# A two-layer sequence kernel: fewer setup stages, and one copy moved from VectorE to ScalarE

## The chip, the cores and the metric

The kernel runs on one core of one Trainium2 chip. The metric is the device time of one execution in microseconds (us). TensorE (PE), VectorE (DVE), ScalarE (ACT) and GpSimd (POOL) each run their own instruction list in order and meet only at semaphores; SyncE (SP) issues the DMAs.

## The reference, cut to what matters

Input: x of 2 items (b) x 1024 tokens x 256 features. Four parts in sequence, each added to x and followed by a layer norm:

```
x = norm(x + mamba(x))      # projection; 4-tap causal conv + silu over 640 channels;
                            # dt = softplus(x@Wdt + bias); dA = -exp(A_log)*dt; chunked scan, 8 heads
x = norm(x + bitffn(x))     # ternary weights
x = norm(x + delta(x))      # 16 heads (h); each: q, k, v0, v1 = silu(conv4(x @ W_h))
                            #   beta = sigmoid(x@Wb); g = -exp(A_log)*softplus(x@Wa + dt_bias)
                            #   gated delta rule: per chunk a unit lower triangular inverse and a state
x = norm(x + ffn(x))
```

## The kernel before, in words

Channels or tokens lie on the 128 partitions; a chunk is 128 tokens, so there are NC = 8 chunks to an item. The program is a row of stages. `stage` (line 61) opens a block in which every engine gets its list and closes it with a barrier of all engines (line 67): nothing of a stage starts before everything of the one before has ended.

**Start.** `constants` (line 82) is a stage of its own: POOL draws masks, PE and DVE turn one of them. A second stage loads x with one DMA (line 2114). A third, at the head of `mamba` (from line 1007), loads the projection weight, the output weight, the taps, biases, head scalars and norm weight (lines 1010 to 1018), and ACT and DVE form -exp(A_log) once all eight have landed (line 1031).

**Convolution.** `projected_conv` (line 602) takes 12 groups: 8 of 128 channels (4 for each item) and 4 of 64 channels. For a group PE makes 1024 columns (line 617) into one of four pairs of PSUM banks, ACT copies them twice (raw, line 634; scaled by the last tap, line 638), DVE adds the other three taps one behind the other (line 659), and ACT puts silu over the result (line 626) after it has copied the next group.

**Step sizes.** `mamba_scalars` (line 677) is the next stage. PE makes 32 products of a 128x128 weight with 8 columns, which the trace shows as 64 matmuls (line 686); DVE and ACT make softplus in five short instructions (ACT with the functions Abs, Exp and Ln); PE sums along the chunk with three masks (line 691); ACT takes three exponentials (line 720). Then `ssm` begins.

**Delta setup.** `delta` begins with a stage (lines 2022 to 2063) that issues five loads and eight stores of a small unit matrix (`seed`). ACT waits for all loads (line 2041). Then `delta_scalars` (line 1084) runs once for each item as a stage of its own: PE products with `w_ba` (line 1097), softplus and sigmoid in DVE and ACT instructions of 128x256, PE sums (lines 1103, 1106), the exponentials, and at last 16 DMAs from SP that store rows to DRAM (line 1162) and that the stage waits for. A last stage lets POOL clear tiles (line 2085).

**Delta steps.** `steps` (line 1219) is one stage with a list of 35 steps written out by hand, 30 of which do everything: scan item b of a head (chunks c = 0 to 7), `follow` (prepare the next item's V, keys, decays and triangular inverse), `conv` (the convolution of the one after) and `past` (project the output of the step before). PE's order is fixed. Small results go through two spare PSUM banks in turn: `take` (line 1401) makes PE wait until the reader of the use before last has emptied the bank. The order of use around the change is z1, vt0, vt1, z2, vt2, vt3, z3: zN is the gate of chunk N, read by ACT (line 1672), and vt0 to vt3 are transposed V, read by `move_v` on DVE (line 1847 on, instruction at 1852), two 128x256 multiplications by a column for each vt. So z2 waits for the move of vt0, vt2 for the move of vt1.

DVE's list in chunk 1 of a step is: `take_keys` (line 1867), the transposition of the blocks for the inverse (1921), move of vt0, tap (1823), `next_state` (1879), move of vt1, `gate_y` (1890), tap. In chunk 2: `take_keys`, tap, move of vt2, eight `weigh` (1831), `next_state`, move of vt3, `gate_y`. PE starts the first product of the next conv group (line 1415) when the last tap is done. ACT's list in chunks 1 and 2 is: `scale_news` (1680, 1683; it frees the scan's next matmuls), in chunk 1 the square of q (1735), then the gate of the next chunk (1672). POOL solves the triangular inverse by 62 short instructions (1364, 1368) and DVE transposes the result (1947).

Of the kernel before, what the change touches and what calls it, by code (L numbers as in the profile page):

```python
# [18 lines left out]
F32 = mybir.dt.float32  # L19
# [62 lines left out]
def constants(nc, k, banks):  # L82
    with stage(nc, "zeroed", "selected", "blocks_drawn", "below_ready", "below_copied") as (
            block, zeroed, selected, blocks_drawn, below_ready, below_copied):
        @block.gpsimd
        def _(pool):
            pool.memset(k.ident[:, :], 0.0)
            pool.memset(k.identb[:, :], 0.0)
            pool.memset(k.ones[:, :], 1.0)
            pool.memset(k.mean_of[:, :], 1.0 / D)  # L90
            pool.memset(k.upto[:, :], 1.0)
            pool.memset(k.after[:, :], 1.0)
            pool.memset(k.far[:, :], 0.0)
            pool.memset(k.block_of[:, :], 1.0)
            pool.memset(k.block_after[:, :], 1.0)
            pool.memset(k.eps5[:, :], 1e-5)
            pool.memset(k.eps6[:, :], 1e-6).then_inc(zeroed, 1)
            pool.wait_ge(zeroed, 1)
            sel = pool.affine_select
            for m in (k.ident, k.identb):  # L100
                sel(out=m[:, :], in_=m[:, :], compare_op=ALU.not_equal, fill=1.0, base=0,
                    pattern=[[-1, P]], channel_multiplier=1)

            sel(out=k.upto[:, :], in_=k.upto[:, :], compare_op=ALU.is_ge, fill=0.0, base=0,
                pattern=[[1, P]], channel_multiplier=-1)

            sel(out=k.after[:, :], in_=k.after[:, :], compare_op=ALU.is_gt, fill=0.0, base=0,
                pattern=[[-1, P]], channel_multiplier=1)

            sel(out=k.far[:, :], in_=k.far[:, :], compare_op=ALU.is_ge, fill=FAR, base=0,  # L110
                pattern=[[0, 4], [1, P]], channel_multiplier=-1)

            sel(out=k.block_after[:, :], in_=k.block_after[:, :], compare_op=ALU.is_ge, fill=0.0,
                base=-BL, pattern=[[1, P]], channel_multiplier=-BL)
            sel(out=k.block_of[:, :], in_=k.block_of[:, :], compare_op=ALU.is_ge, fill=0.0,
                base=0, pattern=[[1, P]], channel_multiplier=-BL).then_inc(selected, 1)
            pool.wait_ge(selected, 1)
            sel(out=k.block_of[:, :], in_=k.block_of[:, :], compare_op=ALU.is_ge, fill=0.0,
                base=BL - 1, pattern=[[-1, P]], channel_multiplier=BL).then_inc(blocks_drawn, 1)

        @block.tensor
        def _(pe):
            pe.wait_ge(blocks_drawn, 1)
            pe.matmul(banks[0][:, 0:P], k.block_of[:, :], k.block_after[:, :], start=True,
                      stop=True).then_inc(below_ready, 1)

        @block.vector
        def _(dve):
            dve.wait_ge(below_ready, 1)
            dve.tensor_copy(k.later_block[:, :], banks[0][:, 0:P])  # L130
            dve.tensor_copy(k.after_r[:, :], k.after[:, :])
# [468 lines left out]


def projected_conv(nc, pairs, raw, steps, plain=()):

    S, T = len(steps), len(steps) + len(plain)
    with stage(nc, "product", "evacuated", "tapped", "ready", "chained") as (
            block, product, evacuated, tapped, ready, chained):
        @block.tensor
        def _(pe):  # L610
            for s, (w, cols, *_) in enumerate([*steps, *plain]):
                m = w.shape[2]
                if s >= 4:
                    pe.wait_ge(evacuated, s - 3)
                for j in range(L // W):
                    for c in range(KT):
                        mm = pe.matmul(pairs[s % 4][0:m, j * W:(j + 1) * W], w[:, c, :],
                                       cols[:, c, j * W:(j + 1) * W], start=c == 0, stop=c == KT - 1)
                mm.then_inc(product, 1)

        @block.scalar
        def _(act):
            def silu(s):
                act.wait_ge(tapped, s + 1)
                out = steps[s][4]
                act.activation(out, out, ACT.Silu).then_inc(ready, 1)

            for s, (w, cols, taps, bias, out) in enumerate(steps):
                m = w.shape[2]
# [3 lines left out]
                src = pairs[s % 4][0:m, :]  # L633
                act.activation(raw[0:m, s % 2, TAPS - 1:], src, ACT.Copy)
                if bias is None:
                    act.activation(out, src, ACT.Copy, scale=taps[:, TAPS - 1:TAPS]).then_inc(evacuated, 1)
                else:
                    act.activation(out, src, ACT.Identity, scale=taps[:, TAPS - 1:TAPS],
                                   bias=bias).then_inc(evacuated, 1)
                if s >= 1:  # L640
                    silu(s - 1)
            for s in range(S, T):
                act.wait_ge(product, s + 1)
                act.activation(plain[s - S][2], pairs[s % 4][:, :], ACT.Silu).then_inc(evacuated, 1)
                if s == S:
                    silu(S - 1)
            if S == T:
                silu(S - 1)

        @block.vector  # L650
        def _(dve):
            n = 0
            for s, (w, cols, taps, bias, out) in enumerate(steps):
                m = w.shape[2]
                dve.wait_ge(evacuated, s + 1)
                for j in range(TAPS - 1):
                    if j:
                        dve.wait_ge(chained, n)
                    ins = dve.scalar_tensor_tensor(out=out, in0=raw[0:m, s % 2, j:j + L],
                                                   scalar=taps[:, j:j + 1], in1=out,  # L660
# [6 lines left out]


DT, UPTO_M, AFTER_M, ALL_M, LOGD_M = range(5)


def mamba_scalars(nc, k, banks, t, x):


    both = lambda ap: ap.rearrange("p (c b h) -> p c b h", b=B, h=MH)
    bias = t.per_head[:, 0, :].unsqueeze(1).unsqueeze(1).to_broadcast([P, NC, B, MH])
    rate = t.nega[:, :].unsqueeze(1).unsqueeze(1).to_broadcast([P, NC, B, MH])
    with stage(nc, "projected", "moved", "softened", "step", "sums_ready") as (
            block, projected, moved, softened, step, sums_ready):
        @block.tensor  # L680
        def _(pe):
            for c in range(NC):
                for b in range(B):
                    for kt in range(KT):
                        u = (c * B + b) * MH
                        mm = pe.matmul(banks[0][:, u:u + MH], x[:, kt, b * L + c * C:b * L + (c + 1) * C],
                                       t.w[:, kt, MIN - MH:], start=kt == 0, stop=kt == KT - 1)
            mm.then_inc(projected, 1)
            pe.wait_ge(step, 3)
            for j, m in enumerate((k.upto, k.after, k.ones)):  # L690
                mm = pe.matmul(banks[1 + j][:, 0:NC * B * MH], m[:, :],
                               t.u[:, 2, :, :, :].rearrange("p c b h -> p (c b h)"), start=True, stop=True)
            mm.then_inc(sums_ready, 1)

        @block.vector
        def _(dve):
            dve.wait_ge(projected, 1)
            dve.tensor_tensor(t.u[:, 0, :, :, :], both(banks[0][:, 0:NC * B * MH]), bias, ALU.add).then_inc(moved, 1)
            dve.wait_ge(moved, 1)

            dve.tensor_scalar(t.u[:, 2, :, :, :], t.u[:, 0, :, :, :], 0.0, None, ALU.max).then_inc(step, 1)
            dve.wait_ge(step, 1)
            dve.wait_ge(softened, 3)
            dve.tensor_tensor(t.all[:, :, :, DT, :], t.u[:, 2, :, :, :], t.u[:, 1, :, :, :], ALU.add).then_inc(step, 1)
            dve.wait_ge(step, 2)
            dve.tensor_tensor(t.u[:, 2, :, :, :], t.all[:, :, :, DT, :], rate, ALU.mult).then_inc(step, 1)
            dve.wait_ge(step, 3)
            dve.tensor_copy(t.all[:, :, :, LOGD_M, :], t.u[:, 2, :, :, :])

        @block.scalar  # L710
        def _(act):
            act.wait_ge(moved, 1)
# [6 lines left out]
            for j in range(3):  # L719
                act.activation(t.all[:, :, :, UPTO_M + j, :], both(banks[1 + j][:, 0:NC * B * MH]), ACT.Exp)  # L720
# [1470 lines left out]
```

## Time and profile before

| | |
|---|---|
| median of 3 runs | 2956.75 us (2954.98 to 2958.12) |
| the profiled execution | 2961.55 us, span 2959.5 us |
| busy share of PE, DVE, ACT, POOL | 89%, 65%, 47%, 55% |
| mean granted TensorE clock | 0.955 |
| delta steps | from 497.9 us; 30 full steps, each 68.0 us |

Times in the views are counted from the first instruction of the span. A busy PE is not PE at its peak, since ends of matmuls are modelled and overlap.

### The profile page before, as it was taken

What the parts mean: (1) busy time and instruction counts of PE and PEld (TensorE: products, weight loads), DVE (VectorE), ACT (ScalarE), POOL (GpSimd) and SP (SyncE); (2) the same over time, 40 slices, a digit from 0 to 9 for tenths busy, and PEclk for the clock granted to TensorE, in tenths of its full rate; (3) what the DMA queues carried; (4) which work ended last, traced back from release to release, by engine and by line L of the source; (5) the groups of instructions that cost most, each with busy time, mean ns of one, the idle gap of its engine ahead of it and who ended that gap; (6) DMA issues with size and microseconds to landing.
All of it is one profiled execution on the core that took longest, in us unless ns stands there. A gap on an engine that the chain in (4) does not pass through costs nothing. (4 is left out here: it accounts for less than half of the span.)

```text
span 2959.5 us, 51086 instructions
## 1 busy us (share of the span) xinstructions
PE 2636.6 (89%) x18554; PEld 1838.1 (62%) x18554; DVE 1916.1 (65%) x3898; ACT 1377.4 (47%) x2581; POOL 1642.4 (55%) x3457
## 2 busy tenths in 40 slices
PE   5797863699999999999999999999999999998697
PEld 2554542467667766767767767767767676676343
DVE  5474531577777777777777777777777777774233
ACT  4342421355554555555555555555545555543222
POOL 0481430666666666666666666666666666664101
PEclk9798885799999999999999999999999999999799
DMA  1000001011111111121111111111111111110000
GB/s 52 1 1 30 1 14 39 27 58 49 40 47 40 47 40 51 37 60 53 47 61 40 47 40 47 41 51 37 54 52 54 62 40 47 40 48 8 30 8 21
DMA packets 99464, 115.74 MB, mean 39 GB/s; under 512 B 75024, under 2 KB 77968, under 8 KB 90768
## 3 DMA queue, kind: packets, MB, share of 16 engines
q1 hardware_dynamic: 99216, 112.49, 12.1%
q8 instruction: 149, 2.44, 0.3%
q14 instruction: 99, 0.81, 0.1%
HBM read 101.20 MB, written 2.88 MB: 35 GB/s over the span
## 5 line engine op out<-in xcount | busy, mean ns | idle before, releaser
L1415 PE MATMUL psum<-x,d_w 128*128 128x512 f32 x1024 | 501.6, 614 | 52.6 <-DVE d_cv L1823 25.0
L1368 POOL TENSOR_TENSOR d_inv<-d_inv,d_prod 128x126 f32<-128x126 f32 (+22 forms) x992 | 365.9, 369 | 77.7
L1364 POOL TENSOR_TENSOR d_prod<-d_inv,d_blk 128x126 f32<-128x126 f32 (+22 forms) x992 | 351.0, 354 | 77.5 <-DVE d_blk L1921 2.3
L1680 ACT ACTIVATE d_Und<-psum,d_sc 128x128 f32<-128x128 f32 x448 | 140.2, 364 | 479.1 <-PE psum L1465 479.0
L1415 PEld LDWEIGHTS psum<-x,d_w 128*128 128x128 f32 x1024 | 187.6, 196 | 209.1 <-issue 153.5
L1424 PE MATMUL psum<-d_wz,x 128*128 128x256 f32 x1024 | 272.4, 389 | 3.4 <-DVE d_V L1852 0.2
L1823 DVE SCALAR_TENSOR_TENSOR d_cv<-psum,d_taps,d_cv 128x1023 f32<-128x1023 f32 (+2 forms) x192 | 243.5, 1268 | 20.3 <-ACT d_cv L1694 19.1
L1867 DVE SCALAR_TENSOR_TENSOR d_rest<-psum,d_mine,d_V 128x128 f32<-128x128 f32 x448 | 135.9, 345 | 175.0 <-PE psum L1524 174.8
L1455 PE MATMUL psum<-d_yq,d_wo 128*128 128x512 f32 x520 | 244.6, 604 | 0.8 <-ACT d_yq L1666 0.8
L1879 DVE SCALAR_TENSOR_TENSOR d_S<-d_S,d_mine,psum 128x128 f32<-128x128 f32 x384 | 115.7, 344 | 177.9 <-PE psum L1479 177.9
L1672 ACT ACTIVATE d_z<-psum 128x256 f32<-128x256 f32 x256 | 98.4, 384 | 269.6 <-PE psum L1424 269.6
L1347 POOL COPY d_TTc<-d_E 32x512 f32<-32x512 f32 x128 | 79.0, 617 | 215.6 <-DVE d_E L1831 209.7
L1424 PEld LDWEIGHTS psum<-d_wz,x 128*128 128x128 f32 x1024 | 176.2, 192 | 25.1 <-DVE d_V L1852 9.4
L1465 PE MATMUL psum<-d_rest,d_TT 128*128 128x128 f32 x896 | 148.3, 288 | 44.8 <-DVE d_rest L1867 44.8
L1465 PEld LDWEIGHTS psum<-d_rest,d_TT 128*128 128x128 f32 x896 | 120.6, 192 | 81.6 <-issue 80.3
L1890 DVE SCALAR_TENSOR_TENSOR d_y<-psum,d_iq,d_z 128x256 f32<-128x256 f32 x256 | 122.6, 479 | 60.7 <-PE psum L1487 60.7
L1487 PEld LDWEIGHTS psum<-d_Un,d_PT 128*128 128x128 f32 x1024 | 152.9, 192 | 14.2 <-ACT d_Un L1683 0.2
L1487 PE MATMUL psum<-d_Un,d_PT 128*128 128x128 f32 x1024 | 159.8, 279 | 0.0
L1793 ACT ACTIVATE d_G<-d_G,d_ngc 128x128 f32<-128x128 f32 x512 | 156.4, 388 | 1.2
L1831 DVE SCALAR_TENSOR_TENSOR d_E<-psum,d_sc,d_G 128x128 f32<-128x128 f32 x512 | 135.3, 342 | 32.5 <-PE psum L1431 32.5
L1389 POOL TENSOR_TENSOR d_G<-d_G,d_far 128x1024 f32<-128x1024 f32 x64 | 149.7, 2361 | 1.0 <-DMA d_G<-rows 1.0
L1374 POOL TENSOR_TENSOR d_qe<-d_qe,d_cq 128x1024 f32<-128x1024 f32 x64 | 149.9, 2363 | 0.1
(301 smaller groups left out, 6038.9 us busy)
## 6 DMA issues: line engine op xcount, KB each, us to landing
d_G<-rows SPq DMA_DIRECT2D x32, 1024.0 KB, 5.1
d_qe<-rows SPq DMA_DIRECT2D x32, 1024.0 KB, 4.6
d_w<-in_w_heads SPq DMA_DIRECT2D x17, 512.0 KB, 3.3
d_inv<-seed SPq DMA_DIRECT2D x32, 256.0 KB, 2.6
d_TT<-d_TTc SPq DMA_DIRECT2D x128, 64.0 KB, 2.3
d_wz<-in_w_gates SPq DMA_DIRECT2D x16, 256.0 KB, 3.0
d_wo<-in_w_out SPq DMA_DIRECT2D x16, 256.0 KB, 2.6
x<-in_x SPq DMA_DIRECT2D x1, 2048.0 KB, 7.8
```

The costliest lines, as they stand in the source:

```text
L1364: pool.tensor_tensor(prod, T[:, 0:m, j:j + 1].to_broadcast([P, m, w]), mid(A[:, j, j + 1:], m), ALU.mult).then_inc(solve_step, 1)
L1368: pool.tensor_tensor(T[:, 0:m, j + 1:], T[:, 0:m, j + 1:], prod, ALU.add).then_inc(solve_step, 1)
L1374: ins = pool.tensor_tensor(qe(o)[:, :, r, :], qe(o)[:, :, r, :], q, ALU.mult)
L1389: pool.tensor_tensor(g, g, mid(t.far[:, :], 4 * R), ALU.add).then_inc(masked, 1)
L1415: mm = pe.matmul(wide[:, j * W:(j + 1) * W], t.w[:, kt, w * P:(w + 1) * P], x[:, kt, b * L + j * W:b * L + (j + 1) * W], start=kt == 0, st ...
L1424: mm = pe.matmul(pair(out), x[:, kt, b * L + c * C:b * L + (c + 1) * C], t.wz[:, kt, :], start=kt == 0, stop=kt == KT - 1)
L1455: mm = pe.matmul(out[:, :], t.wo[:, r, i * P:(i + 1) * P], t.yT[:, r, :], start=r == 0, stop=r == R - 1)
L1465: mm = pe.matmul(banks[3][:, r * P:(r + 1) * P], TT(b)[:, c * R + r, :], rest[:, r * P:(r + 1) * P], start=True, stop=True)
L1487: mm = pe.matmul(banks[4][:, r * P:(r + 1) * P], PT(b)[:, c, r, :], t.Un[:, c % 2, r * P:(r + 1) * P], start=c == 0 and r == 0, stop=r == ...
L1680: ins = act.activation(t.Und[:, c % 2, r * P:(r + 1) * P], banks[3][:, r * P:(r + 1) * P], ACT.Copy, scale=sc(b)[:, 2, c, r:r + 1])
L1793: ins = act.activation(g, g, ACT.Exp, bias=t.ngc[:, u // R, u % R:u % R + 1])
L1823: dve.scalar_tensor_tensor(out=out[:, j:], in0=wide[:, 0:L - j], scalar=t.taps[:, s, TAPS - 1 - j:TAPS - j], in1=out[:, j:], op0=ALU.mult, ...
```

## The change

1. One stage in place of three at the start. `constants` becomes a function that POOL runs inside mamba's loading stage and draws only what is still used. x is loaded by two DMAs, and all eight DMAs are issued in a row.
2. The convolution takes 10 groups of 128 channels, the mixed one (B and C) first; a DMA moves its upper 64 partitions to a tile of their own. `mamba_scalars` is dissolved into this stage (`conv_and_scalars`): PE makes the step sizes behind group 1, ACT does Abs, Exp, Ln behind group 3, DVE its part behind groups 1 and 4, PE the sums behind group 5, ACT the last exponentials at the end. Three PSUM pairs take turns in place of four.
3. `delta_setup` replaces the setup stage, both `delta_scalars` stages and the clearing stage by one. Both items go through each instruction together, the first half of the stores is issued by SP and the second by ACT, and the wait for their landing stands in `steps`, ahead of the first read of the rows.
4. `move_v` goes from DVE to ACT: around `scale_news`, in chunks 1 and 2.

```diff
-def constants(nc, k, banks):
-    with stage(nc, "zeroed", "selected", "blocks_drawn", "below_ready", "below_copied") as (
...
+def constants(pool, k, zeroed):
+    pool.memset(k.ident[:, :], 0.0)
...
-def projected_conv(nc, pairs, raw, steps, plain=()):
-def mamba_scalars(nc, k, banks, t, x):
+def conv_and_scalars(nc, k, banks, pairs, raw, t, x, steps):
...
+        @block.sync
+        def _(sp):
+            for b in range(B):
+                sp.wait_ge(ready, b + 1)
+                cols = slice(b * L, (b + 1) * L)
+                sp.dma_start(t.xbc[0:DS, 5, cols], t.xbc[DS:2 * DS, 4, cols]).then_inc(shifted, 16)
+            sp.wait_ge(shifted, 16 * B)
         @block.tensor
...
+            for s, (w, cols, *_) in enumerate(steps):
+                if s >= 3:
+                    pe.wait_ge(evacuated, s - 2)
...
+                if s == 1:
+                    for c in range(NC):
+                        for b in range(B):
+                            for kt in range(KT):
+                                u = (c * B + b) * MH
+                                mm = pe.matmul(dt_bank[:, u:u + MH], x[:, kt, b * L + c * C:b * L + (c + 1) * C],
+                                               t.w[:, kt, MIN - MH:], start=kt == 0, stop=kt == KT - 1)
+                    mm.then_inc(projected, 1)
+                if s == 5:
+                    pe.wait_ge(step, 3)
+                    for j, m in enumerate((k.upto, k.after, k.ones)):
...
         @block.scalar
+                act.activation(raw[:, s % 2, TAPS - 1:], src, ACT.Copy)
+                act.activation(out, src, ACT.Identity, scale=taps[:, TAPS - 1:TAPS], bias=bias_).then_inc(evacuated, 1)
                 if s >= 1:
                     silu(s - 1)
+                if s == 3:
+                    act.wait_ge(moved, 1)
+                    act.activation(t.u[:, 1, :, :, :], t.u[:, 0, :, :, :], ACT.Abs).then_inc(softened, 1)
...
+            silu(S - 1)
+            act.wait_ge(sums_ready, 1)
+            for j in range(3):
+                act.activation(t.all[:, :, :, UPTO_M + j, :], both(sums[j]), ACT.Exp)
         @block.vector
+                if s == 1:
+                    dve.wait_ge(projected, 1)
+                    dve.tensor_tensor(t.u[:, 0, :, :, :], both(dt_bank), bias, ALU.add).then_inc(moved, 1)
...
+                if s == 4:
+                    dve.wait_ge(step, 1)
+                    dve.wait_ge(softened, 3)
...
 def mamba(nc, k, banks, pairs, x, weights, a):
+                sp.dma_start(per_head[:, :, :], a.mamba_heads).then_inc(loaded, 16)
+                sp.dma_start(x[:, 0, :], a.x[0:P, :]).then_inc(loaded, 16)
+                sp.dma_start(x[:, 1, :], a.x[P:, :]).then_inc(loaded, 16)
                 sp.dma_start(w[:, :, :], a.in_proj.rearrange("(k p) f -> p k f", p=P)).then_inc(loaded, 16)
...
+            @block.gpsimd
+            def _(pool):
+                constants(pool, k, zeroed)
...
-def delta_scalars(nc, k, banks, t, a, x, b):
+def delta_setup(nc, k, banks, t, a, x, rows_stored):
...
+        @block.sync
+            sp.dma_start(wba, a.w_ba.rearrange("(k p) f -> p k f", p=P)).then_inc(loaded, 16)
+            sp.dma_start(heads, a.delta_heads).then_inc(loaded, 16)
...
+            sp.wait_ge(rows_moved, 1)
+            for b in range(B):
+                for m in range(2):
+                    for c in range(4):
+                        store(sp, 0, b, m, c)
...
+        @block.tensor
+            pe.wait_ge(loaded, 32)
+            for b in range(B):
+                for c in range(NC):
+                    for j in range(KT):
+                        mm = pe.matmul(banks[b][:, c * HH:(c + 1) * HH], x[:, j, b * L + c * C:b * L + (c + 1) * C],
+                                       wba[:, j, :], start=j == 0, stop=j == KT - 1)
...
+        @block.scalar
+            act.wait_ge(step, 4)
+            for j, f in enumerate((NUPTO, AFTER, ALL)):
+                for b in range(B):
+                    ins = act.activation(field(b, f), by_head(item(banks[2 + j], b)), ACT.Exp)
...
+            for b in range(B):
+                for m in range(2):
+                    for c in range(4):
+                        store(act, 1, b, m, c)
...
 def steps(nc, k, banks, t, a, x, rows_stored, *todo):
                 if conv:
+                    if not it.before:
+                        sp.wait_ge(rows_stored, 16 * 32)
...
+                def move_v(m):
+                    act.wait_ge(spare_ready, at[f"vt{m}"] + 1)
+                    for i in range(2):
+                        c = 2 * m + i
+                        ins = act.activation(V(o)[:, c, :], spare(f"vt{m}")[:, i * R * P:(i + 1) * R * P], ACT.Copy,
+                                             scale=t.root[:, c:c + 1])
+                    ins.then_inc(given(f"vt{m}"), 1)
...
+                    if follow and c in (1, 2):
+                        move_v(2 * c - 2)
                     if scan:
                         scale_news(c)
+                    if follow and c in (1, 2):
+                        move_v(2 * c - 1)
...
-                def move_v(m):
-                    dve.wait_ge(spare_ready, at[f"vt{m}"] + 1)
-                    for i in range(2):
-                        c = 2 * m + i
-                        ins = dve.tensor_scalar(V(o)[:, c, :], spare(f"vt{m}")[:, i * R * P:(i + 1) * R * P],
-                                                t.root[:, c:c + 1], None, ALU.mult)
...
-                    if follow and c == 1:
-                        since(dve, roots, z["roots"])
-                        move_v(0)
...
-                if follow and c in (1, 2):
-                    move_v(1 if c == 1 else 3)
```

## Rows read from the trace of the kernel before

**Rows 1.** Windows: stretch, its length; busy us (instructions) of each engine; PEclk; DMA; GB/s

```profile
25.00:70.00 45.00, 43.42 (x96) 17.10 (x96) 36.28 (x29) 32.27 (x32) 0.00 (x0) 1.00 0.00 0
70.00:81.00 11.00, 0.00 (x0) 0.00 (x0) 9.01 (x8) 5.98 (x6) 0.00 (x0) 0.65 0.00 1
81.00:95.00 14.00, 13.79 (x64) 13.73 (x64) 0.10 (x1) 0.00 (x0) 0.00 (x0) 0.50 0.00 1
...
1010.00:1078.00 68.00, 64.81 (x530) 47.90 (x529) 50.04 (x111) 35.73 (x72) 44.89 (x102) 1.00 0.14 44
```

**Rows 2.** Waits of PE: who waited for whom, us in total, times, longest

```profile
PE psum L1444 <- DVE d_V L1852: 47.2, 33, 2.5
```

**Rows 3.** Timeline of PE in a full step: start, us, instruction, idle before

```profile
1023.22 0.63 PE L1444 MATMUL psum<-ident,d_cv 128*128 128x128 f32 x4 [1.45 <-DVE d_V L1852]
```

**Rows 4.** Timeline of DVE in the same step, chunks 1 and 2

```profile
1019.73 0.85 DVE L1852 TENSOR_SCALAR d_V<-psum,d_root 128x256 f32<-128x256 f32 x2
1020.48 1.29 DVE L1823 SCALAR_TENSOR_TENSOR d_ck<-psum,d_taps,d_ck 128x1023 f32<-128x1023 f32 x1
...
1022.19 0.88 DVE L1852 TENSOR_SCALAR d_V<-psum,d_root 128x256 f32<-128x256 f32 x2
1022.98 0.49 DVE L1890 SCALAR_TENSOR_TENSOR d_y<-psum,d_iq,d_z 128x256 f32<-128x256 f32 x1
```

**Rows 5.** Timeline of ACT in the same step

```profile
1016.87 1.12 ACT L1694 ACTIVATE d_ck<-psum,d_taps 128x1024 f32<-128x1024 f32 x1 [1.42 <-PE psum L1415]
1018.69 0.63 ACT L1680 ACTIVATE d_Und<-psum,d_sc 128x128 f32<-128x128 f32 x2 [0.71 <-PE psum L1465]
```

**Rows 6.** Timelines of POOL and DVE where the inverse is done

```profile
1049.69 0.23 POOL L1368 TENSOR_TENSOR d_inv<-d_inv,d_prod 128x16 f32<-128x16 f32 x1
...
1051.63 1.04 DVE L1947 STREAM_TRANSPOSE d_Tc<-d_inv 128x512 f32<-128x512 f32 x1
```

**Rows 7.** Timeline of the start (SP, ACT); DMA issues: count, KB, us to landing

```profile
7.31 0.43 SPq L2114 DMA_DIRECT2D x<-in_x  x1
16.02 0.38 SPq L1010 DMA_DIRECT2D m_w<-in_in_proj  x1
...
20.14 0.43 SPq L1018 DMA_DIRECT2D m_nw<-in_mamba_norm  x1
24.10 0.21 ACT L1031 ACTIVATE m_nega<-m_heads 128x8 f32<-128x8 f32 x1 [6.80 <-DMA m_nw<-in_mamba_norm]
...
x<-in_x SPq DMA_DIRECT2D x1, 2048.0 KB, 7.8
```

**Rows 8.** Timeline of convolution and step sizes (runs of equal instructions merged)

```profile
25.29 43.42 PE L617 MATMUL psum<-x,m_w 128*128 128x512 f32 x96 [19.21 <-PEq L67]
30.83 1.02 ACT L634 ACTIVATE m_raw<-psum 128x1024 f32<-128x1024 f32 x1 [6.52 <-PE psum L617]
...
32.98 46.20 DVE L659 SCALAR_TENSOR_TENSOR m_xbc<-m_raw,m_taps,m_xbc 128x1024 f32<-128x1024 f32 x36 [8.47 <-ACT m_xbc L638]
...
81.06 13.79 PE L686 MATMUL psum<-m_w,x 128*128 128x8 f32 x64 [12.36 <-PEq L67]
...
95.55 1.28 ACT L715 ACT_TABLE_LOAD   x1
96.84 0.31 ACT L715 ACTIVATE m_u<-m_u 128x128 f32<-128x128 f32 x1
...
101.33 0.61 ACT L720 ACTIVATE m_all<-psum 128x128 f32<-128x128 f32 x3 [1.17 <-PE psum L691]
```

**Rows 9.** Timeline of the delta setup

```profile
424.41 0.38 SPq L2026 DMA_DIRECT2D d_wba<-in_w_ba  x1
...
434.31 7.06 PE L1097 MATMUL psum<-d_wba,x 128*128 128x64 f32 x32 [16.84 <-PEq L67]
...
450.97 10.12 SPq L1162 DMA_DIRECT2D rows<-d_rows  x16
...
497.97 6.39 PE L1415 MATMUL psum<-x,d_w 128*128 128x512 f32 x8 [19.05 <-PEq L67]
```

More of the change, by code:

```diff
@@ L599, in _ @@
                 invert("out", G - 1)
-def projected_conv(nc, pairs, raw, steps, plain=()):
-    S, T = len(steps), len(steps) + len(plain)
-    with stage(nc, "product", "evacuated", "tapped", "ready", "chained") as (
-            block, product, evacuated, tapped, ready, chained):
+DT, UPTO_M, AFTER_M, ALL_M, LOGD_M = range(5)
+def conv_and_scalars(nc, k, banks, pairs, raw, t, x, steps):
+    S = len(steps)
+    both = lambda ap: ap.rearrange("p (c b h) -> p c b h", b=B, h=MH)
+    bias = t.per_head[:, 0, :].unsqueeze(1).unsqueeze(1).to_broadcast([P, NC, B, MH])
+    rate = t.nega[:, :].unsqueeze(1).unsqueeze(1).to_broadcast([P, NC, B, MH])
+    dt_bank = banks[6][:, 0:NC * B * MH]
+    sums = [banks[7][:, j * P:j * P + NC * B * MH] for j in range(3)]
+    with stage(nc, "product", "evacuated", "tapped", "ready", "chained", "shifted", "projected", "moved", "softened", "step",
+               "sums_ready") as (
+            block, product, evacuated, tapped, ready, chained, shifted, projected, moved, softened, step, sums_ready):
+        @block.sync
[5 more added lines that the diff above has]
+            sp.wait_ge(shifted, 16 * B)
@@ L632, in _ @@
                     act.wait_ge(tapped, s - 1)
[L633 to L639, printed above, removed]
+                src = pairs[s % 3]
+                act.activation(raw[:, s % 2, TAPS - 1:], src, ACT.Copy)
+                act.activation(out, src, ACT.Identity, scale=taps[:, TAPS - 1:TAPS], bias=bias_).then_inc(evacuated, 1)
                 if s >= 1:
                     silu(s - 1)
[L642 to L648, printed above, removed]
+                if s == 3:
+                    act.wait_ge(moved, 1)
+                    act.activation(t.u[:, 1, :, :, :], t.u[:, 0, :, :, :], ACT.Abs).then_inc(softened, 1)
+                    act.wait_ge(softened, 1)
+                    act.activation(t.u[:, 1, :, :, :], t.u[:, 1, :, :, :], ACT.Exp, scale=-1.0).then_inc(softened, 1)
+                    act.wait_ge(softened, 2)
+                    act.activation(t.u[:, 1, :, :, :], t.u[:, 1, :, :, :], ACT.Ln, bias=k.ones[:, 0:1]).then_inc(softened, 1)
+            silu(S - 1)
+            act.wait_ge(sums_ready, 1)
+            for j in range(3):
+                act.activation(t.all[:, :, :, UPTO_M + j, :], both(sums[j]), ACT.Exp)
         @block.vector
@@ L666, in _ @@
                         ins.then_inc(tapped, 1)
-DT, UPTO_M, AFTER_M, ALL_M, LOGD_M = range(5)
-def mamba_scalars(nc, k, banks, t, x):
[L675 to L712, printed above, removed]
-            act.activation(t.u[:, 1, :, :, :], t.u[:, 0, :, :, :], ACT.Abs).then_inc(softened, 1)
-            act.wait_ge(softened, 1)
-            act.activation(t.u[:, 1, :, :, :], t.u[:, 1, :, :, :], ACT.Exp, scale=-1.0).then_inc(softened, 1)
-            act.wait_ge(softened, 2)
-            act.activation(t.u[:, 1, :, :, :], t.u[:, 1, :, :, :], ACT.Ln, bias=k.ones[:, 0:1]).then_inc(softened, 1)
-            act.wait_ge(sums_ready, 1)
-            for j in range(3):
-                act.activation(t.all[:, :, :, UPTO_M + j, :], both(banks[1 + j][:, 0:NC * B * MH]), ACT.Exp)
@@ L1137, in _ @@
+            ins.then_inc(step, 1)
+            dve.wait_ge(softened, 4)
+            for b in range(B):
+                dve.tensor_scalar(field(b, NUPTO), field(b, NUPTO), -1.0, None, ALU.mult)
         @block.scalar
         def _(act):
+            act.wait_ge(loaded, 32)
+            act.activation(nega, heads[:, 1, :], ACT.Exp).then_inc(decayed, 1)
             act.wait_ge(moved, 1)
-            act.activation(t.beta[:, :, :], t.beta[:, :, :], ACT.Exp, scale=-1.0).then_inc(beta_exp, 1)
-            act.activation(t.u[:, 1, :, :], t.u[:, 0, :, :], ACT.Abs).then_inc(softened, 1)
+            act.activation(u[1], u[0], ACT.Abs).then_inc(softened, 1)
```

310 lines of the change are left out of this document (128 added, 182 removed).

## The prediction

> **What bounds the kernel now.** I read the windows first, then the waits of PE, then timelines of the places that the change touches. In a full delta step PE is busy for 64.8 of 68.0 us at full clock, while ScalarE has 35.7 and VectorE 50.0 [rows 1]; 30 such steps are 2042 us of the 2959.5, so the reader is to see that PE sets the pace there and that a step can only lose what PE idles. The largest such idle time has one cause: PE waits for VectorE's move of V, 47.2 us in all, 33 times [rows 2], in a full step 1.45 us ahead of vt2 [rows 3]. Before the steps the reader is to see the opposite: engines standing one behind the other. Nothing runs beside the loads until 24.10 [rows 7]; PE is idle from 68.7 to 81.06 while VectorE works off the convolution, VectorE then idles through 13.8 us of tiny matmuls [rows 8]; between 434 and 498 most of the time is DMA issue and waiting [rows 9]. These are serial chains, and each is costed from its first to its last instruction.
>
> **A. Start.** Before, x was issued at 7.31, the rest from 16.02 on, the last had landed at 24.10 and PE began at 25.29 [rows 7, 8]. x took 7.8 us to land, the others 8.1 (16.02 to 24.10). After, SP can issue at about 0.8, and the head scalars (some 0.6 us of issue) go first: x begins at 1.4 and has landed at 9.2. If the others then need their whole 8.1 us, all is there at 17.4; if the 1.7 MB of their two weights (by their shapes) go at the rate of x (2.1 MB in 7.8 us less some 2 of latency, an estimate: half of what the last small load took, 20.14 to 24.10, behind the others), at 13.9. PE follows 1.2 us later as it did (24.10 to 25.29), so at 18.6 or 15.1: gain 6.7 to 10.2, and I take the middle, **8.4**. POOL's masks lie beside the loads; without that cover they would cost the some 6 us that the first stage took. VectorE's small clears are hidden there too.
>
> **C. Convolution and step sizes.** Before: 25.29 to 101.94 (101.33 + 0.61), 76.7 us [rows 8]. After, counted from PE's first matmul at 0. Prices: PE's first group 5.5 us (25.29 to 30.83), each other 3.45 (43.42 less 5.5, over 11); both ACT copies 2.15 (30.83 to 32.98); VectorE 3.85 a group (46.20 / 12); silu some 1.1, as one pass over 1024 columns takes 1.0 at line 634; a table load 1.28 [rows 8].
> PE has groups 0 and 1 at 9.0 and then makes the 64 tiny matmuls. At half clock they took 13.8 [rows 1]; here they start at full clock, where nothing shows their price. Half of it, 6.9, is the lower end, 13.8 the upper: a row with PE at rest shows the clock falling from 1.00 to a mean of 0.65 [rows 1], and these matmuls, 14 us of them at 98% busy, did not raise it. I take the middle, 10.4, and 4.9 for group 2 (3.45 at full clock, 6.4 at half, as the same 8 matmuls at line 1415 took [rows 9]). Group 2 is in PSUM at 24.3, VectorE starts it at 26.4 after idling since 15.4, and ends groups 2 and 3 at 34.1. ACT has the silu of group 2 done at 31.4 and then stands in Abs, Exp and Ln with two table loads, 3.5 us, queued ahead of group 4's copies: these end at 37.0, VectorE idles 2.9. Group 4 ends at 40.9, its small instructions at 41.9; group 5 runs to 45.8. PE waited for the third of these (41.6), makes the sums (three matmuls, some 1.6) until 43.2, and only then makes group 6, from a cold clock in 5.5: 48.7, copied at 50.9. VectorE idles 5.1 and does groups 6 to 9 until 66.3. Silu, a table load, three exponentials (0.61): 69.3. Gain **7.4**. What the two groups fewer save on VectorE (7.7) and the stage of the step sizes (81.06 to 101.94, 20.9) is so mostly given back as VectorE's waits. With every PE figure at its low end the stage ends at 62.3 (gain 14.4), at the high end at 75.1 (gain 1.6). The DMA that moves C's half (0.25 MB a time) starts after group 0 and is needed only after the stage: hidden; without the cover it would cost some 3 us.
>
> A rule of the Trainium skill speaks against this part. The row shows the table load in 1.28 us and the activation right behind it, at 96.84 [rows 8]. "ScalarE: Activation LUTs", section "What ACT_TABLE_LOAD costs", says that a switch to another set costs 1.28 us and besides a drain of about 1.38, 2.66 in all. By that, the three switches between the groups would delay the copies by some 4 us more; the sum keeps the row.
>
> **D. Delta setup.** Before, setup begins at 424.41 and the steps at 497.97 [rows 9]. After: two small loads, some 2.5 us (an estimate; the last of eight loads took 3.9, 20.14 to 24.10 [rows 7]): 426.9. PE's products for both items 2 x 7.06 = 14.1: 441.0. From the end of these (441.37) to the first store (450.97) one item took 9.6 us [rows 9]; the same instructions are now twice as wide. Two table loads in it (2.6) don't grow, the other 7.0 may grow by anything from 0 to 7.0; I take 5.7, near the top, since the instructions are short chains one behind the other: 456.3. There ACT issues 16 stores. SP needed 10.1 us for 16 [rows 9]; no row shows ACT issuing one. SP's cheapest issue took 0.38, which would make 6.1, and I take twice SP's as the upper end, 20.2. With SP's 10.1: 466.4, barrier 0.4: 466.8. Gain **31.2**. From the ends of its parts (loads 3.9, widths 0 to 7.0, issue 6.1 to 20.2) it lies between 18 and 41; the outer ends need all at once. SP's own 16 stores start earlier, as soon as the rows are copied, and are covered. POOL's clears, once a stage, lie beside PE's products. The wait for the stores moves in front of SP's first read of the rows; behind it in SP's queue stands only that read, and PE's four conv groups come before POOL uses its data. Uncovered it would cost 2 us.
>
> **S. Delta steps.** VectorE's chain in chunks 1 and 2 now lacks the moves of vt0 and vt1: starts 1019.73 to 1020.48 and 1022.19 to 1022.98, 0.75 + 0.79 = 1.54 us [rows 4]. Its third tap so ends 1.54 earlier, and PE's next conv product starts on that. PE gets as far if the 1.45 goes [rows 3]. ScalarE's price for 128x256 with a column as scale isn't shown; 128x128 takes 0.36 (0.63 for two), 128x1024 takes 1.12 [rows 5], so about 0.47, a pair 0.85. Vt0 fits: ACT's tap ends at 1017.99 and `scale_news`, queued behind the move, could start only at 1018.69, after an idle 0.71 [rows 5]; the pair would end at 1018.8, and a begin overlaps by 0.1. Behind `scale_news` (1019.32, and 0.3 for its plain copy) vt1's move ends about 1020.4, well before PE stood at the bank (1021.77, 1023.22 less 1.45). Q's square and the gate stand behind it, with slack of over 1 us. I take it that vt2 and vt3 find such room too, as ACT idles for nearly half the step. Next late is VectorE's tap, which gives the 1.54. Later in the step the solve on POOL isn't sped up: it ends at 1049.92 and VectorE picks it up at 1051.63 [rows 6], so up to 1.7 can be gained and 1.54 fits, barely. What VectorE is spared by the moves of vt2 and vt3 is off the path. In the second step of the list and in the last that prepares a successor the solve is picked up at once, so nothing there: 30 x 1.54 = **46.2**. Ends: 0 (the next paragraph), and 50 (30 x 1.7).
>
> **Sum.** 8.4 + 7.4 + 31.2 + 46.2 = 93.2. The profiled execution took 2961.55 (span 2959.5 and 2.05 around it): 2868.4 after. It lies 4.8 us above the median of 2956.75; from the median 2863.6, **2864**.
>
> **Rivals.** (1) *The moves give PE nothing.* The solve's slack of 1.7 us is all there is, and if ACT's scaled copy costs more than I interpolate, `scale_news` starts late by what PE gained. For it: the tight fit of vt0. Against: only 35.7 us of ACT's 68 are busy. Then A, C and D alone: 2956.75 - 47.0 = 2910. (2) *The clock in the convolution is not in the middle.* At full clock throughout 2857, at half 2869. (3) *ACT issues stores at twice SP's cost*: 10.1 more, 2874. (4) *The table switches cost what the page says*: some 4 more, 2868. (5) *Slower than before: ScalarE becomes the scan's bound.* Place: the two pairs of moves in each of chunks 1 and 2, ahead of and behind `scale_news` on ACT, on whose output the next state matmul waits. Price: if all four pairs delay the scan and PE's wait for vt1 stays, 4 x 0.85 = 3.4 a step, 102 us, less 47.0: 3012. It decides from 47.0 / 30 = 1.6 us a step. Against: two of the pairs would have to lie on the path with no idle time to go into, and ACT idles for 32 of 68 us [rows 1].
> That the stages don't merge as told has no ground: the waits are in the diff. That loads issued at once share one set of DMA engines is in A's lower end.
>
> **How the numbers follow.** Forecast 0.62; (1) 0.12; (2) 0.14; (3) 0.05; (4) 0.04; (5) 0.03. A measurement of this kernel tells about 0.2%, 6 us, from no change. The range 2848 to 2891 takes in the ends of A and C, most of D's, half of the gain of S lost, and rivals 2 to 4; left out are rival 1 in full, rival 5 and a corner of the forecast. All cases but (5) are faster by over 6 us: 0.96; same 0.01; slower 0.03.
>
> **What would show it.** PE's first convolution matmul at 15 to 18.6. The 64 tiny matmuls in 7 to 14 us, VectorE idle some 10 us before group 2, 3 before group 4, 5 before group 6. First delta conv matmul some 47 us sooner than 497.97, with 16 DMA issues of ACT at its end. Steps of 66.5 us; PE's wait for V gone; the inverse picked up within 0.3 us of POOL's last instruction. I am wrong if steps stay above 67.5, if ACT's pair of moves takes over 1.1 us, or if the setup still has a pause of over 10 us in which only DMAs are issued.

## The result and the profile after

| | before | after |
|---|---|---|
| median of 4 runs each, same chip | 2955.86 us | 2858.77 us (2858.13 to 2862.85) |
| profiled execution, its span | 2961.55, 2959.5 us | 2859.1, 2857.4 us |
| mean granted clock | 0.955 | 0.965 |

The kernel after takes 0.9673 of the time before, 95% interval 0.9657 to 0.969. The forecast was 2864 us, range 2848 to 2891. The two profiled executions differ by 102.45 us, the medians by 97.1: the execution shown of before lay 5.7 us above its median, the one of after 0.3.

By stages, from the timelines (starts and ends of the same events in both):

| term | before, us | after, us | gained | forecast |
|---|---|---|---|---|
| A, first instruction to PE's first conv matmul | 25.3 | 15.0 | 10.3 | 8.4 |
| C, from there to the last exponential | 76.7 | 72.2 | 4.4 | 7.4 |
| D, first load of the setup to the first delta conv matmul | 73.6 | 40.5 | 33.1 | 31.2 |
| S, VectorE's first pick-up of an inverse to its last, 31 intervals | 2105.1 | 2058.2 | 46.9 | 46.2 |
| all else | | | 7.7 | 0 |

A full step went from 68.05 to 66.51 us, 1.55 us less in 29 of the 31 intervals. The first interval gave 2.0 us (65.24 to 63.23) and the last 0.1.

In the timelines SPq and ACTq are the instruction queues of SyncE and ScalarE as they issue DMAs; PEq is that of TensorE, whose line 67 is the barrier of the stage before. Start, timeline of SP: eight issues in a row, where x stood alone and the others came 8.7 us later [rows 7].

```profile
0.81 0.39 SPq L960 DMA_DIRECT2D m_heads<-in_mamba_heads  x1
1.26 0.41 SPq L961 DMA_DIRECT2D x<-in_x  x1
...
4.79 3.97 SPq L967 DMA_DIRECT2D m_nw<-in_mamba_norm  x1
```

Convolution, timeline of PE (start, us, instruction, idle before). The stage's first matmul stands at 15.00 (25.29 before [rows 8]); the 64 tiny matmuls are now in its middle.

```profile
15.00 9.96 PE L599 MATMUL psum<-x,m_w 128*128 128x512 f32 x16 [15.00 <-PEq L67]
24.79 11.12 PE L607 MATMUL psum<-m_w,x 128*128 128x8 f32 x64
35.76 16.69 PE L599 MATMUL psum<-x,m_w 128*128 128x512 f32 x32
59.44 0.80 PE L613 MATMUL psum<-m_u,upto 128*128 128x128 f32 x2 [6.99 <-DVE m_u L669]
...
60.88 16.01 PE L599 MATMUL psum<-x,m_w 128*128 128x512 f32 x32
```

Timeline of VectorE in the same stage: its work is shorter by two groups, but it waits four times, 20.4 us in all (4.47, 7.84, 2.83 and 5.30).

```profile
35.95 0.29 DVE L661 TENSOR_TENSOR m_u<-psum,m_heads 128x128 f32<-128x128 f32 x1 [4.47 <-PE psum L607]
...
44.34 7.76 DVE L652 SCALAR_TENSOR_TENSOR m_xbc<-m_raw,m_taps,m_xbc 128x1024 f32<-128x1024 f32 x6 [7.84 <-ACT m_xbc L629]
54.93 3.93 DVE L652 SCALAR_TENSOR_TENSOR m_xbc<-m_raw,m_taps,m_xbc 128x1024 f32<-128x1024 f32 x3 [2.83 <-ACT m_xbc L629]
...
68.78 15.44 DVE L652 SCALAR_TENSOR_TENSOR m_xbc<-m_raw,m_taps,m_xbc 128x1024 f32<-128x1024 f32 x12 [5.30 <-ACT m_xbc L629]
```

Delta setup, timelines of ACT and SP. One stage; SP's 16 stores lie beside the exponentials and ACT's own 16, and the next stage follows 1.3 us behind the end of ACT's last issue (442.71).

```profile
423.89 1.28 ACT L1167 ACT_TABLE_LOAD   x1
425.19 0.63 ACT L1167 ACTIVATE d_PT<-d_PT 128x512 f32<-128x512 f32 x1
...
432.38 0.62 ACTq L1064 DMA_DIRECT2D rows<-d_PT  x1
...
433.72 8.99 ACTq L1064 DMA_DIRECT2D rows<-d_PT  x14
```

```profile
430.25 10.82 SPq L1064 DMA_DIRECT2D rows<-d_PT  x16
443.94 0.36 SPq L1295 DMA_DIRECT2D d_G<-rows  x1
```

In the waits of PE the line with d_V, 47.2 us before [rows 2], is down to 0.7 us:

```profile
PE psum L1462 <- ACT d_V L1708: 0.7, 1, 0.7
```

A full step, timeline of ACT where `move_v` now stands (line 1708) [rows 5], then POOL's last instruction of the solve and VectorE's pick-up [rows 6]: 1052.33 to 1052.63, 0.3 us, where it was 1.7.

```profile
1019.41 1.12 ACT L1721 ACTIVATE d_ck<-psum,d_taps 128x1024 f32<-128x1024 f32 x1 [1.42 <-PE psum L1433]
1020.42 0.83 ACT L1708 ACTIVATE d_V<-psum,d_root 128x256 f32<-128x256 f32 x2
1021.24 0.62 ACT L1698 ACTIVATE d_Und<-psum,d_sc 128x128 f32<-128x128 f32 x2
```

```profile
1052.10 0.23 POOL L1386 TENSOR_TENSOR d_inv<-d_inv,d_prod 128x16 f32<-128x16 f32 x1
...
1052.63 1.05 DVE L1968 STREAM_TRANSPOSE d_Tc<-d_inv 128x512 f32<-128x512 f32 x1
```

### The profile page after: what moved, and what is told of

It is laid out like the page before. It is cut to its first block and busy times, and to the rows that moved or that the text cites. A ratio compares the mean times of both kernels' runs of the same rounds, so it can differ in the third digit from the quotient of the medians.

```text
span 2857.4 us, 50838 instructions
## 1 busy us (share of the span) xinstructions
PE 2615.4 (92%) x18530; PEld 1831.5 (64%) x18530; DVE 1810.8 (63%) x3627; ACT 1467.0 (51%) x2823; POOL 1637.2 (57%) x3447
## 5 line engine op out<-in xcount | busy, mean ns | idle before, releaser
L1497 PE MATMUL psum<-d_Und,d_K 128*128 128x256 f32 x448 | 145.2, 406 | 5.5 <-ACT d_Und L1698 4.1
```

The source lines that it names most:

```text
L1497: pe.matmul(pair(banks[2]), K(b)[:, c, :], t.Und[:, c % 2, :], start=True, stop=True).then_inc(state_add, 1)
```

## Experiments

The time of each is the median of 4 runs; "of before" is the ratio to runs of the kernel before on the same chip. Those took 2955.6 to 2956.2 us as a median in all comparisons, so that absolute times can be compared too. All but the first two start from the kernel after.

**1. The moves alone.** The kernel before, with `move_v` on ACT as in part 4 of the change and nothing else.

```diff
 # ACT, chunks 1 and 2
+    if follow and c in (1, 2):
+        move_v(2 * c - 2)
     if scan:
         scale_news(c)
+    if follow and c in (1, 2):
+        move_v(2 * c - 1)
```

> The kernel before with one part of the change: the four moves of V on ScalarE. My theory: the delta steps and only they change, to 66.5 us each as in the kernel after (68.05 before), 30 x 1.55 = 46.5 us less, 2956 - 46.5 = 2909.5 us. PE's wait for VectorE's d_V is gone from the waits, and VectorE picks up the inverse 0.25 to 0.3 us behind POOL's last instruction (1.7 before). Rival 1 (part of the gain of the steps came from other edits, as the smaller setup or the clock): steps between 66.6 and 68, over 2912 us. Rival 2: the some 7.7 us between the two traces that the forecast had no term for (the mamba stages' end and the last net) come along with the moves: 2902 us. By my theory they don't: the stretch from the first ssm matmul to the first delta load is as long as before, within 2 us.

Measured: 2906.5 us, 0.9834 of before (0.9819 to 0.9849). Steps of 66.5 us, inverse picked up after 0.13 to 0.22 us (once 0.72). The steps' gain is independent of the other parts: from the first inverse to the last the trace has 2058.3 us, the kernel after 2058.2, the kernel before 2105.1. Neither rival holds for the steps. The last sentence of my expectation fails, though: the stretch from the first `ssm` matmul to the first load of the delta setup is the one of before in its code, and took 316.3 us (321.7 in the profile of before). I come back to it below.

**2. The moves of chunk 1 alone.**

```diff
 # before: ACT as above, but
+    if follow and c == 1:
 # VectorE keeps
     if follow and c == 2:
         move_v(2)
     ...
     if follow and c == 2:
         move_v(3)
```

> The kernel before with the moves of vt0 and vt1 (chunk 1) on ScalarE, those of vt2 and vt3 (chunk 2) still on VectorE. My theory: VectorE's chain that PE waits for is spared 0.75 + 0.79 us by the moves of chunk 1 alone and the other two are off the path: the same steps of 66.5 us, 2909.5 us. Rival 1 (each chunk's moves give their half): steps of 67.3, 2933 us. Rival 2 (PE waited for the move of vt2, and the moves of chunk 2 are what counts): steps near 68, above 2945 us.

Measured: 2905.9 us, 0.983 of before (0.9815 to 0.9844); steps of 66.5 us. All of S comes from vt0 and vt1, 1.55 us a step; the moves of vt2 and vt3 could have stayed where they were.

**3. A longer solve.** POOL clears a tile that nothing reads before it starts.

```diff
     pool.wait_ge(blocks_in, z["blocks_in"] + 1)
+    pool.memset(t.pause[:, :], 0.0)        # 128x1024; half of it in experiment 4
```

> The kernel after with one clear of 128x1024 (0.95 us on POOL by the trace, into a tile that nothing reads) ahead of each solve. My theory: after the change the solve ends only some 0.24 us ahead of being late (picked up after 0.27 us, 0.03 where VectorE waits for it), so it becomes the bound: steps grow by 0.95 - 0.24 = 0.71 us, the first and last step by 0.95, in all 23 us: 2882 us. Before the change the same clear would have been covered by the 1.7. Rival 1 (PE, at 97% of the step, bounds it and the solve has room elsewhere): no change, 2859 us. Rival 2 (all of the 0.95 shows): 30 us, 2889.

Measured: 2905.5 us (2897.1 to 2909.6), twice the growth I expected. VectorE now waits for the inverse in every step. But the steps come in two lengths, as the windows of two neighbours show (length, PE, PEld, DVE, ACT, POOL busy, granted clock):

```profile
787.90:855.20 67.30, 64.81 (x531) 48.07 (x529) 47.14 (x104) 38.93 (x81) 45.74 (x104) 1.00 0.18 56
855.20:924.10 68.90, 66.39 (x530) 48.58 (x529) 47.14 (x104) 38.91 (x81) 45.78 (x104) 0.98 0.13 39
```

The 67.3 are 0.8 over 66.5; the cap as I had read it said 0.71. In 9 of the 31 intervals of this execution 1.6 more came on top. The windows and the PE timeline of that step say where: PE waits for the tap that VectorE does behind the late inverse, and the conv product behind this wait took 3.34 us at a clock of 0.73, in the next step the same four matmuls 1.98 at 1.00, behind the same wait of 0.88.

```profile
859.00:863.00 4.00, 3.12 (x6) 1.03 (x5) 3.28 (x7) 0.71 (x2) 1.62 (x5) 0.73 0.62 112
926.70:930.70 4.00, 2.84 (x50) 1.53 (x42) 3.93 (x9) 1.79 (x3) 1.98 (x1) 1.00 0.65 107
```

```profile
860.35 3.34 PE L1434 MATMUL psum<-x,d_w 128*128 128x512 f32 x4 [0.88 <-DVE d_cv L1858]
...
929.23 1.98 PE L1434 MATMUL psum<-x,d_w 128*128 128x512 f32 x4 [0.88 <-DVE d_cv L1858]
```

In the kernel after PE waits 0.43 there, and no step is longer than 66.5. So the solve bounds the step, and PE standing this much longer can cost the clock too. The theory was right in its mechanism and missed this second price. By their times (2905 to 2910) and mean clocks (0.955 to 0.959, against 0.960) the three runs without a profile had more such steps; no trace shows it.

**4. Half of it.** The cleared tile is 128x512.

> As the kernel with the longer solve, with a clear of half the size (128x512, some 0.48 us). There each step grew by 0.8 us and, in 9 of 31 steps of the profiled run, by 1.6 more, in which TensorE's granted clock had fallen right behind its pause. My theory: the solve bounds from 0.24 us on, so each step grows by 0.25 to 0.3, 8 to 9 us in all, 2867 us; if the shorter pause makes the clock fall as often as the longer one, 14 us more, 2881 us. Rival 1 (the clock falls only behind the longer pause): steps of 66.8 throughout, 2867. Rival 2 (half the clear is covered): 2859.

Measured: 2869.0 us (2866.3 to 2872.3), 10 over the kernel after. Steps of 66.9 us, three of the 31 intervals at 67.0 to 67.2, none at 68. In the profiled execution (2866.3 us) the clock stays up, as rival 1 has it; two of the other runs took 5 to 6 us more, and no trace shows why. The clear took 0.53 us and lengthened the step by 0.40, the larger one took 0.95 and lengthened it by 0.78: the room is 0.13 to 0.17 us, and not the 0.24 that I had read from the pick-up. But the same wait was 0.86 us here against 0.88 there, so its length by itself does not tell the two apart:

```profile
1056.58 1.98 PE L1434 MATMUL psum<-x,d_w 128*128 128x512 f32 x4 [0.86 <-DVE d_cv L1858]
```

PE's later wait ahead of line 1484 (1483 in the kernel after) doesn't either: it took 0.79 us in all three kernels. What experiment 3 has alone is a second wait just ahead of the first, and it has it in the steps with and without a fall:

```profile
858.76 0.70 PE L1543 MATMUL psum<-d_S,d_key 128*128 128x256 f32 x2 [0.28 <-DVE d_S L1905]
```

So the two waits together are a likely cause and not a shown one: no kernel varied them one by one.

**5. All stores on SP.**

```diff
 # SP, behind its own 16
+    sp.wait_ge(rows_exp, 1)
+    for b, m, c in ...: store(sp, 1, b, m, c)
 # ACT
-    act.wait_ge(rows_exp, 1)
-    for b, m, c in ...: store(act, 1, b, m, c)
```

> The kernel after with ScalarE's 16 stores of the delta setup issued by SP behind its own 16, as SP did before the change. My theory: the setup's end is DMA issue, 0.65 us each on either queue: SP needs 32 x 0.66 = 21.1 us from 430.3, until 451.6 instead of ScalarE's 442.7, 9 us more: 2868 us. Rival (the stores' transfers or their completions bound it and not the issue): no change within 2 us, 2859.

Measured: 2867.7 us (2860.2 to 2869.1), 0.9691 of before (0.9671 to 0.971), 8.9 over the kernel after. SP's row is the term itself, 32 issues of 0.65 us:

```profile
433.22 20.75 SPq L1064 DMA_DIRECT2D rows<-d_PT  x32
455.21 0.36 SPq L1295 DMA_DIRECT2D d_G<-rows  x1
```

From the first of these stores to the next stage it is 22.0 us against 13.7 in the kernel after: the end of the setup is bound by issue.

**6. Softplus early.**

```diff
 # ACT: Abs, Exp, Ln behind the copies of group 3 -> before those of group 2
 # DVE: its five instructions of the step sizes behind group 1's taps (three stood behind 4's)
 # PE: the three sums
-    if s == 5:
+    if s == 2:
         pe.wait_ge(step, 3)
```

> The kernel after with the step sizes' middle moved forward: ScalarE's Abs, Exp and Ln before its copies of group 2 (while PE makes that group), VectorE's four small instructions right behind, PE's three sums behind group 2 instead of group 5. My theory: VectorE's waits of 2.8 us before group 4 (ScalarE's tables) and of 5.3 before group 6 (PE waited for the step sizes) have these causes and go; of the sums 1.2 us come back before group 3. The stage from PE's first matmul to the last exponential takes 65.3 us instead of 72.2: 2852 us. Rival 1 (PE's clock falls before group 3, behind the sums): group 3 takes 5.7 instead of 3.45 us, stage 67.6, 2854. Rival 2 (VectorE's waits come from the copies and buffers, not from these chains): no change, 2859.

Measured: 2851.5 us (0.9641 of before, 0.9626 to 0.9655), stage 63.7 us by the trace, where 65.3 was expected. VectorE's waits of 2.83 and 5.30 have gone, only 0.45 came back, and groups 3 to 9 run in one piece:

```profile
44.26 3.93 DVE L652 SCALAR_TENSOR_TENSOR m_xbc<-m_raw,m_taps,m_xbc 128x1024 f32<-128x1024 f32 x3 [3.42 <-ACT m_xbc L636]
48.64 26.95 DVE L652 SCALAR_TENSOR_TENSOR m_xbc<-m_raw,m_taps,m_xbc 128x1024 f32<-128x1024 f32 x21 [0.45 <-ACT m_xbc L636]
```

**7. The tiny matmuls spread.**

```diff
+    # behind each large matmul of groups 1 to 4 one pair; none in a block behind group 1
+    if 1 <= s <= 4:
+        n = 4 * (s - 1) + KT * j + c
+        for kt in range(KT): mm = pe.matmul(dt_bank[:, u:u + MH], ...)
 # ACT: Abs, Exp, Ln behind the copies of group 6; PE's sums behind group 8
```

> The kernel after with the tiny matmuls of the step sizes not in one block behind group 1 but one accumulated pair behind each large matmul of groups 1 to 4; Abs, Exp and Ln behind ScalarE's copies of group 6, the sums behind group 8. My theory: the block's price is its clock and the cold group behind it; spread out, four pairs cost some 1.7 us a group at full clock (they took 11.1 / 4 = 2.8 at a mean of 0.63), VectorE waits 1.3 a group for groups 1 to 4 and some 3 before group 7 for the tables: stage 58.8 us instead of 72.2, 2845 us. Rival 1 (tiny matmuls cost the same wherever they stand, 2.8 a group, but the large ones keep full clock): stage 63, 2850. Rival 2 (they pull the clock down wherever they stand): groups of 6.4 + 2.8 us, stage above 72, 2859 or more.

Measured: 2843.9 us (0.9619 of before, 0.9603 to 0.9635), stage 58.0 us. The timeline of PE and one window show the price of a pair, and the clock, which stayed at 1.00 until 63 us, 3 us behind the last product:

```profile
30.75 1.10 PE L599 MATMUL psum<-x,m_w 128*128 128x512 f32 x2
31.69 0.51 PE L607 MATMUL psum<-m_w,x 128*128 128x8 f32 x4
32.05 1.10 PE L599 MATMUL psum<-x,m_w 128*128 128x512 f32 x2
```

```profile
21.00:43.00 22.00, 22.00 (x100) 13.63 (x100) 15.42 (x12) 14.28 (x14) 0.00 (x0) 1.00 0.11 25
```

Each product shows as two matmuls. From one large product to the next is 1.30 us, a large one alone 0.86 (3.45 / 4): 0.44 for a pair of two products, 7.0 us for all 16 pairs, against 11.1 in the block and 13.8 at half clock before [rows 1]. The windows of the kernel after over the block and over group 2 show the other side:

```profile
24.80:35.80 11.00, 11.00 (x66) 11.00 (x64) 6.53 (x6) 4.46 (x4) 0.00 (x0) 0.63 0.11 25
35.80:42.20 6.40, 6.40 (x10) 2.80 (x11) 0.52 (x2) 0.01 (x1) 0.00 (x0) 0.58 0.00 0
```

PE was busy for all of these 11 us, and the clock fell nevertheless; group 2 behind it took 6.4 us instead of 3.45.

**8. Later waits and three issuing engines.**

```diff
 # start: m_wo and m_nw count on a semaphore that is waited for at the end of the next stage
-    sp.wait_ge(loaded, 16 * 8)
+    sp.wait_ge(loaded, 16 * 6)
 # setup: 32 stores
-    SP 16, ACT 16
+    SP 11, ACT 11, POOL 10
```

> The kernel after with two further steps that the trace suggests. First stage: the loads of the output weights and of the norm's column are waited for a stage later. Delta setup: the 32 stores shared over three issuing engines, 11 on SP, 11 on ScalarE, 10 on GpSimd (which is idle by then). My theory: PE's first matmul some 2 us sooner than 15.0, as the last two loads no longer count; and since issue is what bounds the setup's end, ScalarE is done after 11 issues, 3 us sooner than 442.7: 2854 us. Rival (GpSimd's issue costs more than 1.2 us each, no row shows one): the setup ends later than now, and nothing is gained, 2857 or more.

Measured: 2851.4 us (0.9643 of before, 0.9629 to 0.9658). PE began at 13.44 instead of 15.00. POOL issued a store in 0.53 us (timelines of SP and POOL):

```profile
427.01 7.00 SPq L1066 DMA_DIRECT2D rows<-d_PT  x11
437.66 0.36 SPq L1300 DMA_DIRECT2D d_G<-rows  x1
```

```profile
427.30 5.25 POOL L1066 DMA_DIRECT2D rows<-d_PT  x10 [17.48 <-DVE d_PT L1154]
```

From first store to next stage it took 10.7 us against 13.7, as expected. The whole setup got only 1.8 us shorter (38.7 against 40.5), since its first two loads took 3.6 us in this execution and 2.3 in the other, in unchanged code. So start and setup are 1.6 and 1.8 us of the 8.0 by which the two profiled executions differ (7.4 by the medians). Most of the rest lies in unchanged code as well: from PE's first matmul to `ssm` it took 70.0 us against 73.0, and from the last inverse to the end 273.0 against 275.3.

**9. Together.** Experiments 7 and 8, with 11, 8 and 13 stores, and the sums' exponentials ahead of the last silu.

> All that helped in one kernel: the tiny matmuls spread over groups 1 to 4, the last two loads of the first stage waited for later, and two small steps more: the 32 stores as 11 on SP, 8 on ScalarE and 13 on GpSimd (which issued one in 0.53 us, ScalarE in 0.64 and from a later start), and the three exponentials of the sums ahead of the last silu, where ScalarE idles 2.8 us. My theory: from the kernel after, spreading 14.2 (72.2 to 58.0 by the trace), the start 1.6, the setup 1.8 + 1.5 for ScalarE's three issues fewer, the exponentials 1.9: 21.0 us, 2858.8 - 21.0 = 2838 us. Rival (the setup's end is held by GpSimd's issues or its software queue, and the silu needs its own table load behind the exponentials on the path): 3 us less gained, 2841.

Measured: **2840.1 us**, 0.9605 of before (0.9591 to 0.9619): 18.7 faster than the kernel after, where I expected 21 (2838) and the rival said 2841. The timeline of ACT at the end of the stage:

```profile
65.98 1.28 ACT L643 ACT_TABLE_LOAD   x1
67.28 0.61 ACT L643 ACTIVATE m_all<-psum 128x128 f32<-128x128 f32 x3
67.90 1.28 ACT L623 ACT_TABLE_LOAD   x1
69.19 1.06 ACT L623 ACTIVATE m_xbc<-m_xbc 128x1024 f32<-128x1024 f32 x1
```

The silu's own table load ends at 69.18, 0.5 us behind the last taps (68.71), so the order gains 1.4 of the 1.9 us (stage to `ssm` 57.4 against 58.8). In the setup SP is the last to issue (its 11 end at 421.3, POOL's 13 at 421.1). From first store to next stage it took 9.9 us, and the whole setup 37.2, 3.3 less than in the kernel after, as expected. But the next stage now follows 2.6 us behind the last issue, where it was 1.3 in the kernel after; what holds it was not isolated.

## Why the prediction was right, step by step

**A** was within its bounds, at the upper end (10.3 of 6.7 to 10.2, its last 0.1 outside). The landing was all done at 13.80, where the picture of the upper end, the two weights at the rate of x, has 13.9. The lower end's picture, in which the others need their whole 8.1 us after x (17.4), was wrong. Experiment 8 puts the last two of them at 1.6 us.

**C** was mis-sized by 3.0 in the profiled execution, and by its own steps. Forecast and trace, counted from PE's first matmul: groups 0 and 1 at 9.0 / 9.8 (the first took 6.6, not 5.5); tiny matmuls until 19.4 / 20.9; group 2 until 24.3 / 27.2, since it ran almost wholly at half clock (6.4 at a mean of 0.58, not the 4.9 in the middle); VectorE on group 2 at 26.4 / 29.3, on group 4 at 37.0 / 39.9, on group 6 at 50.9 / 53.8, the end at 69.3 / 72.2. Everything behind group 2 came as forecast, waits of 2.8 and 5.3 for 2.9 and 5.1. The error is the clock, and the clock differs from execution to execution: with this stage's code unchanged, from PE's first matmul to `ssm` it took 73.0, 72.6, 70.0, 70.0 and 67.9 us in the kernel after and experiments 5, 8, 3 and 4. In the slowest of these the clock was 0.50 for 13.6 us from within the tiny matmuls on (27.6 to 41.2), in the fastest for 6.8 us (28.4 to 35.2). The first group took 5.1 to 6.6 us. So the middle was a fair value and the single trace of after at the slow end. Rival 2 names the quantity rightly, and it is not one case but a spread.

**D** gained 33.1 against 31.2. Loads 2.3 (2.5), products 13.9 (14.1), from these to ACT's first store 12.7 (15.3), ACT's issues 10.3 (10.1). The widening cost less than the 5.7 I took, 3.1. The 1.3 us behind the last issue, where I took 0.4, take back some of this. Rival 3 has gone: ACT's issue costs what SP's does, 0.64 us.

**S** was right in place and size: 1.55 us a step (1.54), the pair of moves on ACT 0.83 us (0.85), `scale_news` right behind at 1021.24, and experiment 2 shows that chunk 1's moves are the whole of it. I had counted 30 such steps; there are 29, and the 2.0 us of the first interval make up for the missing one, which is luck. The cap is shown by experiments 3 and 4: 0.13 to 0.17 us of room is left, and each further delay of the solve lengthens the step. Rivals 1 and 5 have gone by experiment 1.

**The table switches.** A load takes 1.28 us and the activation starts 0.01 to 0.02 us behind it, in the convolution stage as in the setup (423.89 + 1.28, 425.19). The Trainium skill, "ScalarE: Activation LUTs", section "What ACT_TABLE_LOAD costs", adds a drain of about 1.38 us to each switch. The traces differ from it: in the kernel after, 63 of the 113 loads have less than 0.1 us of idle time both before and behind them. So rival 4 has gone.

**The 7.7 us without a term** are mostly a matter of the execution shown, and no run shows them to be an effect of the change. 6.3 of them lie between the first matmul of `ssm` and the first load of the setup: the profile of before has 321.7 us there and all others 313.9 to 318.1, the two with before's code among them (316.3 and 318.1, experiments 1 and 2). TensorE's clock differs there, 0.91 in the profile of before and 0.92 to 0.94 in the others. From VectorE's pick-up of the last inverse to the end it has 276.3, all others 272.8 to 275.8. The execution shown of before lay 5.7 us over its median; by the medians 97.1 - 94.7 = 2.4 us are left without a term. Whether the change has a part in these was not isolated.

**The sum** came out so close in part by luck. A, D and S gave 1.9, 1.9 and 0.7 more than forecast and C 3.0 less. Of the signs named, VectorE's idle time before group 2 was 12.3 us and not some 10, and the first delta conv matmul came 54.0 us sooner and not 47, 6.3 of it from the stretch that had no term.

## What to carry to other kernels

When a stage is dissolved into another, cost the waits that its chain brings along, and put each link where the waiting engine idles anyway: moving the same instructions was worth another 14 us of 72 here. Don't give TensorE a block of tiny matmuls (128x8 here): strewn between large ones these cost 7 us instead of 11, and the clock stayed up. Before speeding up the engine that bounds a loop, read how long every side result lies before it is picked up: that slack (1.7 us here) caps the gain, and small DMAs at a stage's end are priced by issue, so spread them over all engines that can issue (3.3 of 40.5 us here).

## What the runs showed of the hardware

- TensorE's granted clock fell while PE was 100% busy, in the block of 128x8 matmuls (0.95 at 24 to 28 us, 0.50 from 28 to 40; it fell within the block in all six executions traced with it), and stayed at 1.00 when the same matmuls stood between 128x512 ones.
- Behind like pauses of 0.88 us at the same place of a step the clock fell in 9 of 31 intervals of experiment 3 and not in the others; a fall cost 1.6 us. The Trainium skill, "TensorE: Matmul & The Clock Gate", section "What's actually happening", has a free-running window in which the activity is judged, by which it would depend on when a pause falls; the runs fit that and don't prove it.
- A store of 32 partitions (16 KB) is issued in 0.65 us by SP, 0.64 by ACT and 0.53 by POOL, and ACT's sequencer issued its first while the engine still ran its exponentials (432.38, the activations until 434.1).
